# Halving the first four and the last two expert units of a decoder layer, with new order tables

## The edit

The first four units run for tokens 0 to 255 and then for tokens 256 to 511, the last two likewise; a halved unit has both of its products in one PSUM bank. All stages of the expert layer now stand in the order lists. Seven of the eight last fillers of TensorE are gone; one stays. A tiny SiLU (`table`) is put on ScalarE ahead of B2.15. Units no longer use banks bQ and bO, and a piece waits for the last user of its bank. In the lists a piece is a number from 20 on, an expert from 40 on. The lists of the attention stages are also changed in many places; their last lines are shown.

```diff
-EARLY_UP = 2
 FUSED = 2
+FIRST_HALVED, LAST_HALVED = 4, 2
+UNIT, EXPERT, ROUTE = 20, 40, 60
...
-WARM_LAST = 2
...
-        "C1.13 A5.15 C2.13 B2.14 B1a.15 C3.13 E1.12 B1b.15 C1.14 C2.14 B2.15 C3.14 C1.15 fill.0 E1.13 C2.15 C3.15 "
-        "E1.14 ahead.14 ahead.15 E1.15 fill.1 fill.2 fill.3",
...
+        "A4b.15 B1b.14 C2.13 A5.15 C3.13 B2.14 B1a.15 C1.14 B1b.15 C2.14 E1.12 C3.14 B2.15 E1.13 C1.15 up.20 C2.15 "
+        "fill.0 E1.14 C3.15 up.21 up.22 up.23 E1.15 route.60 route.61 up.24 up.25 up.26 up.27 down.40 up.28 up.29 "
+        "down.41 up.30 down.42 up.31 up.32 down.43 up.33 up.34 up.35 down.44 up.36 up.37 up.38 down.45 up.39 up.40 "
+        "up.41 down.46 down.47 down.48",
     "ACT":
...
-        "A5.15 C2.13 B2.14 B1a.15 B1b.15 E1.12 C2.14 B2.15 E1.13 C2.15 E1.14 split_hi.15 E1.15",
...
+        "B2.14 B1a.15 B1b.15 C2.14 E1.12 table.61 B2.15 E1.13 C2.15 silu.20 E1.14 silu.21 split_hi.15 silu.22 E1.15 "
+        "silu.23 silu.24 silu.25 hi.43 silu.26 hi.44 hi.45 silu.27 hi.46 silu.28 tanh.60 silu.29 silu.30 hi.47 "
+        "silu.31 silu.32 silu.33 silu.34 silu.35 silu.36 silu.37 silu.38 silu.39 silu.40 silu.41",
     "DVE":
...
-        "A4b.15 M1.15 M2.15 C1.13 C4.12 D.12 C3.13 C4.13 C1.14 C3.14 E1.12 C4.14 D.13 C1.15 D.14 E1.13 C3.15 C4.15 "
-        "E1.14 D.15 E1.15",
...
+        "A4b.15 M1.15 M2.15 C3.13 C4.13 D.12 D.13 C1.14 C3.14 C4.14 E1.12 E1.13 D.14 C1.15 gate.20 C3.15 C4.15 "
+        "gate.21 E1.14 D.15 E1.15 gate.22 top.60 gate.23 gate.24 gate.25 gate.26 gate.27 gate.28 two.60 weights.60 "
+        "weigh.40 gate.29 weigh.41 gate.30 gate.31 gate.32 gate.33 weigh.42 gate.34 gate.35 gate.36 weigh.43 gate.37 "
+        "weigh.44 gate.38 gate.39 weigh.45 gate.40 gate.41",
     "POOL":
...
-        "rs_after.13 rs_after.14 rs_after.15 split_lo.15",
...
+        "select_a.15 select_b.15 rs_after.14 rs_after.15 split_lo.15 lo.43 lo.44 lo.45 acc.40 acc.41 lo.46 lo.47 "
+        "acc.42 acc.43 acc.44 acc.45",
...
-        def up_banks(u):
-
-            return (bQ, bO) if u == 2 else (bS[u % 2], bT[u % 2])
+        half_banks = (bS0, bS1, bT0, bT1)
+        E_UNITS = E * FC
+        whole, halves = slice(0, N), (slice(0, N // 2), slice(N // 2, N))
+        first, last = range(FIRST_HALVED), range(E_UNITS - LAST_HALVED, E_UNITS)
+        PIECES = ([(u, t) for t in halves for u in first]
+                  + [(u, whole) for u in range(FIRST_HALVED, E_UNITS - LAST_HALVED)]
+                  + [(u, t) for t in halves for u in last])
+
+        def piece_banks(i):
+
+            u, t = PIECES[i]
+            if t == whole:
+                return (bS[u % 2], bT[u % 2])
+            if u in last:
+                return (half_banks[u % 2 + 2 * (t == halves[1])],)
+            return (half_banks[u % 4],)
+
+        def up_out(i, w):
+
+            t, banks = PIECES[i][1], piece_banks(i)
+            return banks[w][:, :] if t == whole else banks[0][:, w * N // 2:(w + 1) * N // 2]
+
+        def last_user(i):
+
+            return max((k for k in range(i) for b in piece_banks(k) if b in piece_banks(i)), default=None)
+
+        def pieces_of(u):
+
+            return [i for i, (v, _) in enumerate(PIECES) if v == u]
+
+        def gated(u, tokens=slice(0, N)):
+
+            return max(i for i in pieces_of(u) if PIECES[i][1] in (whole, tokens) or tokens == whole) + 1
...
-                if n == STEPS - 1:
-                    warm(WARM_LAST)
...
-            def up(u, tokens):
-
+            def up(k):
+
+                i = k - UNIT
+                u, tokens = PIECES[i]
                 e, f = u // FC, u % FC
+                if i == 0:
+                    pe.wait_ge(hT_low, EARLY_ROUTED)
+                    pe.wait_ge(s_max, level(s_max, STEPS - 1))
+                elif i == 2:
+                    pe.wait_ge(exp_done, level(exp_done, STEPS - 1))
+                elif i == FIRST_HALVED:
+                    pe.wait_ge(hT_low, STREAMS)
                 if f == 0:
                     pe.wait_ge(w13_split, e + 1)
+                if last_user(i) is not None:
+                    pe.wait_ge(g_done, last_user(i) + 1)
                 for w in range(2):
-                    o = up_banks(u)[w][:, tokens]
-                    if u >= 3:
-                        pe.wait_ge(g_done, u - 1)
                     c = (2 * e + w) * F + f * P
-                    mm(o, w13_hi[:, c:c + P], hT_hi[:, tokens], start=True, stop=False)
-                    mm(o, w13_lo[:, c:c + P], hT_hi[:, tokens], start=False, stop=False)
-                    if u == 0 and tokens.stop == N:
-                        pe.wait_ge(hT_low, STREAMS)
-                    t = mm(o, w13_hi[:, c:c + P], hT_lo[:, tokens], start=False, stop=True)
-                    if tokens.stop == N:
-                        t.then_inc(up_done, 1)
+                    mm(up_out(i, w), w13_hi[:, c:c + P], hT_hi[:, tokens], start=True, stop=False)
+                    mm(up_out(i, w), w13_lo[:, c:c + P], hT_hi[:, tokens], start=False, stop=False)
+                    mm(up_out(i, w), w13_hi[:, c:c + P], hT_lo[:, tokens], start=False, stop=True).then_inc(up_done, 1)

             def E1(n):


                 if kind_of(n) == ROPE:
                     j = stream_of(n)
-                    if n == STEPS - 1:
-                        warm(WARM_LAST)
-                        pe.wait_ge(gate_done, 2)
-                        pe.wait_ge(res, level(res, n))
-                        for i in range(EARLY_ROUTED):
-                            router(i)
                     pe.wait_ge(h_done, level(h_done, n))
                     pe.wait_ge(k_evac, level(k_evac, STEPS - 1))
                     if j:
                         pe.wait_ge(hT_low, level(hT_low, n - 1))
                     nc.tensor.transpose(bQ[:, cols(j)], H2[:, j, :], ident[:, :]).then_inc(hT_done, 1)

-            def ahead(n):
-
-                u = n - (STEPS - EARLY_UP)
-                if u >= 0:
-                    pe.wait_ge(hT_low, EARLY_ROUTED)
-                    pe.wait_ge(s_max, level(s_max, STEPS - 1))
-                    pe.wait_ge(exp_done, level(exp_done, STEPS - 1))
-                    up(u, first_tokens)
+            def route(k):
+
+                if k == ROUTE:
+                    pe.wait_ge(gate_done, 2)
+                    pe.wait_ge(res, level(res, STEPS - 1))
+                for j in (range(EARLY_ROUTED), range(EARLY_ROUTED, STREAMS))[k - ROUTE]:
+                    router(j)
+
+            def down(k):
+
+                e = min(k - EXPERT, LAST)
+                part = None if e < LAST else k - EXPERT - LAST
+                if e == 0:
+                    pe.wait_ge(w2_ld, 16)
+                pe.wait_ge(g_done, max(gated(u, whole if part is None else halves[part]) for u in range(FC * e, FC * e + FC)))
+                if e >= 2 and not part:
+                    pe.wait_ge(yw_done, e - 1)
+                for j in range(STREAMS) if part is None else range(2 * part, 2 * part + 2):
+                    for f in range(FC):
+                        t = mm(y_of(e, j), G[(FC * e + f) % 4][:, cols(j)],
+                               w2_f[:, (e * FC + f) * P:(e * FC + f + 1) * P], start=(f == 0), stop=(f == FC - 1))
+                    if j == STREAMS - 1 or e == LAST and j >= 1:
+                        t.then_inc(y_ready, 1)

...
-            def down(e):
-
-                pe.wait_ge(g_done, FC * (e + 1))
-                if e >= 2:
-                    pe.wait_ge(yw_done, e - 1)
-                for j in range(STREAMS):
-                    for f in range(FC):
-                        t = mm(y_of(e, j), G[(FC * e + f) % 4][:, cols(j)],
-                               w2_f[:, (e * FC + f) * P:(e * FC + f + 1) * P], start=(f == 0), stop=(f == FC - 1))
-                    if j == STREAMS - 1 or e == LAST and j >= 1:
-                        t.then_inc(y_ready, 1)
-
-            pe.wait_ge(w2_ld, 16)
-            pe.wait_ge(hT_high, STREAMS)
-            for u in range(n_units):
-                up(u, other_tokens if u < EARLY_UP else slice(0, N))
-                if u == 1:
-                    for j in range(EARLY_ROUTED, STREAMS):
-                        router(j)
-                if u % FC == FC - 1 and u // FC >= 1:
-                    down(u // FC - 1)
-            down(E - 1)
...
+            def table(_):
+                nc.scalar.activation(table_set[:, :], idle_b[:, 0:1], ACT.Silu)
+
+            def silu(k):
+
+                i = k - UNIT
+                act.wait_ge(up_done, 2 * i + (1 if PIECES[i][1] == whole else 2))
+                if i >= 2:
+                    act.wait_ge(g_done, i - 1)
+                o = up_out(i, 0)
+                nc.scalar.activation(sg[i % 2][:, 0:o.shape[1]], o, ACT.Silu).then_inc(silu_done, 1)
+
...
+            def gate(k):
+
+                i = k - UNIT
+                u, tokens = PIECES[i]
+                dve.wait_ge(silu_done, i + 1)
+                dve.wait_ge(up_done, 2 * i + 2)
+                if u >= 4:
```

(174 more changed lines are left out.)

## The computation

```python
x = x + jnp.einsum('bso,ho->bsh', attn, wo)
h = _rmsnorm(x, ln2_w).reshape(-1, HID)
logits = jnp.einsum('th,eh->te', h, gate_w)
...
for e in range(E):
    w1 = w13[e, :FFN]
    w3 = w13[e, FFN:]
    g = jax.nn.silu(h @ w1.T) * (h @ w3.T)
    out = out + jnp.einsum('tf,hf->th', g, w2[e]) * wfull[:, e:e + 1]
return x + out.reshape(B, S, HID)
```

## The kernel as it stood

| what | before |
| --- | --- |
| time, median of 3 runs | 148.37 us (147.58 to 148.5) |
| profiled execution | 147.51 us, span 145.8 us on its slowest core |
| spans of the eight cores | 143.7 to 145.8 us |
| PE busy | 130.8 us (90%) |
| PE weight load busy | 96.6 us (66%) |
| DVE busy | 97.8 us (67%) |
| ACT busy | 82.2 us (56%) |
| POOL busy | 75.2 us (52%) |
| PE's share of the chain that ended last | 66% |
| DVE's share of that chain | 21% |

### Its profile

The page is one execution under the profiler, slowest core; times in us unless marked ns, Lnnn a source line. Parts: engine busy times, 40 slices in busy tenths (PEclk is TensorE's granted clock), DMA queues, the critical chain, the costliest instruction groups (busy, mean ns, idle before and its releaser), DMA issues.

```text
span 145.8 us, 2721 instructions; the slowest of 8 cores (143.7 to 145.8 us)
## 1 busy us (share of the span) xinstructions
PE 130.8 (90%) x907; PEld 96.6 (66%) x907; DVE 97.8 (67%) x307; ACT 82.2 (56%) x178; POOL 75.2 (52%) x129
## 2 busy tenths in 40 slices
PE   6899999899949999899999988968999999999940
PEld 2467667566529788787845445436888888889930
DVE  5049857897995668969899978446286355424592
ACT  2675898679832797686685747833673234312100
POOL 8627836494978370740354807765430654463311
PEclk9999999999995999999999999999999999999995
DMA  2779998400002200000000000000000000000002
GB/s 78 146 145 156 325 272 276 111 1 0 0 0 77 64 8 4 0 0 4 2 0 0 4 0 2 0 0 0 4 0 0 0 0 4 0 0 2 0 0 72
DMA packets 6999, 6.41 MB, mean 44 GB/s; under 512 B 1159, under 2 KB 6730, under 8 KB 6730
## 3 DMA queue, kind: packets, MB, share of 16 engines
q1 hardware_dynamic: 6552, 5.95, 16.3%
q10 hardware_dynamic: 434, 0.30, 0.7%
HBM read 4.93 MB, written 0.26 MB: 36 GB/s over the span
## 4 chain that ended last, share of the span: by engine, by line
PE 66%; DVE 21%; issue 4%; ACT 3%; DMA 3%; POOLq 1%; POOL 0%; ACTq 0%; DVEq 0%
PE bank L722 9%; DVE negmax L948 8%; PE bank L672 5%; PE bank L676 5%; PE bank L673 5%; PE bank L578 5%; PE bank L606 4%; PE bank L624 4%; PE bank L636 3%; PE bank L577 3%; PE bank L602 3%; PE bank L470 3%; PE bank L619 3%; PE bank L551 3%; DMA mask_f<-mask_in 3%
## 5 line engine op out<-in xcount | busy, mean ns | idle before, releaser
L948 DVE TENSOR_REDUCE negmax<-bank 128x4 f32<-128x512 f32 x48 | 30.8, 683 | 3.2 <-PE bank L578 3.0
L848 ACT ACTIVATE PT<-bank 128x512 f32<-128x512 f32 x48 | 26.1, 597 | 9.7 <-PE bank L606 5.7
L1182 POOL TENSOR_SCALAR_AFFINE_SELECT PT<-PT 128x512 f32<-128x512 f32 x32 | 19.8, 643 | 11.2 <-ACT PT L848 11.0
L1109 DVE TENSOR_TENSOR G<-sg,bank 128x512 f32<-128x512 f32 x16 | 11.0, 687 | 16.4 <-PE bank L676 14.0
L886 ACT ACTIVATE sg<-bank 128x512 f32<-128x512 f32 x16 | 9.5, 597 | 18.8 <-PE bank L676 18.8
L741 ACT ACTIVATE Qs<-bank 128x512 fp32r<-128x512 f32 x24 | 14.3, 600 | 8.7 <-PE bank L587 4.8
L578 PE MATMUL bank<-KD,Qs 128*128 128x512 f32 x32 | 17.0, 581 | 0.0
L1203 POOL TENSOR_TENSOR rs_post<-rs_post,tab 128x2 f32<-128x2 f32 x8 | 5.7, 707 | 19.7 <-DVE rs_post L1019 19.7
L722 PEld LDWEIGHTS bank<-w_f,G 128*128 128x128 f32 x128 | 15.4, 191 | 0.6
L722 PE MATMUL bank<-w_f,G 128*128 128x128 f32 x128 | 15.4, 275 | 0.0
L672 PE MATMUL bank<-hT_hi,w_hi 128*128 128x512 f32 (+1 forms) x36 | 14.0, 390 | 0.0
(11 more groups left out here) (168 smaller groups left out, 287.8 us busy)
## 6 DMA issues: line engine op xcount, KB each, us to landing
w_f<-w_in SPq DMA_DIRECT2D x1, 2048.0 KB, 11.7
w_f<-w_in SPq DMA_DIRECT2D x1, 1024.0 KB, 15.0
KCD<-KC SPq DMA_DIRECT2D x16, 64.0 KB, 2.4
XLT<-xT_in SPq DMA_DIRECT2D x4, 64.0 KB, 3.3
CLT<-cT_in SPq DMA_DIRECT2D x4, 64.0 KB, 3.2
XL<-x SPq DMA_DIRECT2D x4, 64.0 KB, 4.2
out<-fin SPq DMA_DIRECT2D x4, 64.0 KB, 1.6
Wckv<-w_crosskv ACTq DMA_DIRECT2D x1, 128.0 KB, 4.1
```

The source lines that it names most:

```text
L848: nc.scalar.activation(PT[turn(n)][c][:, :], bT[c % 2][:, :], ACT.Exp, scale=SCALE).then_inc(exp_done, 1)
L948: V.tensor_reduce(negmax[turn(n)][:, c, :], v3(bS[c % 2][:, :], P), AX.X, ALU.max, negate=True).then_inc(s_max, 1)
L1182: G_.affine_select(out=pt, in_=pt, pattern=[[0, 4], [1, P]], compare_op=ALU.is_ge, fill=0.0, base=0, channel_multiplier=-1).then_inc(causa ...
```

## Timing with the edit

New time over old: 0.9728, so faster.

The changed kernel took 143.78 us (median of 4 runs, 143.49 to 145.41) beside 148.28 us for the kernel before (4 runs, 147.58 to 148.5). The ratio is 0.9728 with a 95% interval of 0.9661 to 0.9795: 4.5 us less, three times what was forecast. In some executions of every kernel single cores fall behind by 2 us or more; the ratios leave the worst of these executions out, so a ratio need not be the quotient of the two times given.

The account below looks back on a forecast made before the run. TensorE was taken to bound the kernel from 104 to 138 us, with the gain ahead of that. The terms -1.53 + 0.2 + 0.2 gave about -1.1, with 0.3 us more gained -1.4 us: 147.0 us, range 145.2 to 148.7.

Parts of the forecast that it names:

- the reordered attention lists I take as neutral: Attention stages: the changed order lists were taken as neutral, with no term in the sum.
- Fillers become work: TensorE's wait for the last sequence, ahead of 104 us: up to 1.53 us of filling becomes real work.
- Costs of the table load and of the gate products: Early table load before the attention copy, and two gate products ahead of VectorE's last h: 0.2 us lost each.
- the 0.3 us that I added for short waits: Short idle waits that the pieces can also cover: a further 0.3 us gained.
- The tail unchanged: Behind 138 us: 8 us of mostly VectorE and GpSimd stays, its two groups of tokens being already separate.
- The way to a slower kernel: VectorE's attention work in the last sequences: three 0.72 us waits give about 149.2 us; slower by over 1%: 0.15.

## Looking back

### Why the prediction was wrong

The forecast was 147.0 us in a range of 145.2 to 148.7; measured were 143.78 us. The direction was right, the size was not.

**The step that failed: "the reordered attention lists I take as neutral."** They were the main cause. With the change's attention lists and the expert stage as before, the kernel took 144.83 us beside 147.88 (ratio 0.9819, 0.9742 to 0.9897), and its last `down` ended 2.9 us earlier, of 4.2 us in the whole change.

About 2.0 us of that lie between 40 and 49 us, and their mechanism is shown. In the kernel before, GpSimd made the low part of an expert's weights and cleared a key tile at 40 to 43 us, just when VectorE had to finish the scores' row maximum for the next step. VectorE's subtraction took 1.29 us instead of 0.25 and its 16-column cast 1.71 us instead of 0.18; TensorE idled 2.18 of 6 us, and behind it its granted clock fell to 1.2 GHz for a while on five of eight cores (0.75 on average over 44 to 50 us on core 3). With only these two GpSimd stages moved to other places of the list in the old kernel, the time went from 147.88 to 145.04 us (ratio 0.9816, 0.9729 to 0.9904), and the median span from 145.2 to 141.6 us. With only the clearing moved, as the change does, the cast was back to 0.17 us, the lead at this place was 2.9 us and the median span 142.35 us. With a clearing that no one needs put back at that place, the span went up again by 1.4 us. Two parts make up the 3.6 us: the idle 2.18 us, and the fallen clock. Between the row maxima on either side of this place the five cores whose clock fell (0, 1, 3, 4 and 7) lost 1.2 to 1.5 us against cores 2, 5 and 6, which kept it. The changed kernel moves only the clearing, but its VectorE also comes to the cast and the subtraction earlier, at 38.2 and 38.9 us, where they took 0.18 and 0.73 us.

The rest is open. The change's lists had won another 1.3 us before 40 us and lost 0.7 us behind 49 us, and no run says by which entries.

The signs were in the profile from the start: TensorE had 7.53 us of work and a granted clock of 0.83 between 40 and 50 us, and the clock row has a 5 in one slice of the body. I looked only at the stage that the description named, and treated the lists as a change of order. An order list that decides which engines run side by side has a cost, and the change moved a clearing ahead in GpSimd's.

The Trainium skill, "SBUF — State Buffer", section "Who interferes with whom", says that VectorE and GpSimd share one pair of ports under an exclusive lock: a VectorE instruction in a two-port mode, which a cast can enter, contends with GpSimd, and a VectorE instruction with two SBUF inputs contends with a GpSimd instruction that reads SBUF, and whoever starts first blocks the other for the whole instruction. The traces agree in each case: the cast beside a clearing took 1.71 and 1.53 us and ended 0.03 and 0.04 us behind it, the subtraction (two SBUF inputs) beside a GpSimd subtraction took 1.29 us, and beside a clearing, which reads nothing, 0.26 us. That the cast ran in a two-port mode no trace shows by itself; its times fit it.

**Fillers become work: right.** I expected 1.53 us of removed fillers to be won once four half units stood ready, as TensorE bounds the expert stage. From the last attention transposes to the first `down` the changed kernel needed 9.33 us and the old one 10.99, so 1.66 us. Two more kernels with the halved units needed 9.31 us, four more with the old units 10.99 to 11.01. TensorE stayed busy in all 32.00 us from 104 to 136 on the slowest core. Only 1.2 us of the 1.66 reached the end of the last `down`: on cores 4 to 7 the granted clock was 0.81 to 0.85 from 112 to 118 us, and they took 0.7 to 1.1 us longer for the same matmuls. Nothing in the forecast stood for that.

**Costs of the table load and of the gate products, 0.2 us each: small, as said, and not separated.** The load of 1.28 us came to stand on the chain ahead of the attention copy, and TensorE idled 0.43 us before the transposes that needed it; yet from the last row maximum to these transposes the changed kernel took 8.05 us, the old one 8.28. The gate products do stand ahead of the last h on the chain: the one before it took 0.42 us. I did not run the kernel without them, and the 0.3 us that I added for short waits was not measured by itself.

**The tail unchanged: right.** From the end of the last `down` to the end of the span were 5.8 us both before and after (medians). I had called its 8 us work of mostly VectorE and GpSimd; the table has 4.83 us for VectorE, 1.98 for TensorE and 1.43 for GpSimd.

**The way to a slower kernel**, new waits in VectorE's attention work in the last sequences, did not come: the 8.05 and 8.28 us above hold that stretch. VectorE did lose time in the attention work, but in the old lists, and by held instructions rather than by waits: against the shortest record of the same line and shape, its stretched operations lost 6.24 us on core 3 before and 2.76 us after.

The halved units by themselves are not shown to make the kernel faster. The expert stage of the change on the old attention lists took 148.12 us beside 147.88 (ratio 0.9989, 0.9945 to 1.0033): it won the 1.7 us, but in this combination a copy of 0.60 us on ScalarE stood ahead of one that TensorE needed, which cost 0.8 us on six cores and, with the clock, 2.0 us on two. With the two GpSimd stages moved as well it took 144.88 us beside the 145.04 us of the two moves alone, a difference within the noise. Only the 1.66 us of the stretch itself are shown, and spans of 140.5 to 141.2 us on the three cores that kept their clock there, against a median of 141.6 us with the two moves alone. The change's lists were not at their best either: with the two moves alone the last row maximum ended at 85.31 us, in the changed kernel at 86.28. Whether the two together would be faster was not run.

### What to carry to other kernels

When a diff changes order lists, look for VectorE operations whose record is much longer than the shortest of the same line, and see what GpSimd ran beside them; such a time is not listed as idle or as a wait. Then look at what TensorE did behind it: a gap costs itself and, if the granted clock falls, more (here 2.18 us, and 1.2 to 1.5 us on top). Put GpSimd's clearings and conversions that have slack where VectorE reads PSUM or reduces: row maxima were never held here. Judge a description's headline change only after every slice of the profile with a low clock has been explained.

### What the runs showed of the hardware

- The length of the VectorE instruction doesn't matter: a cast of 16 columns (0.18 us) was held for 1.5 us.
- Row maxima from PSUM were never held: the 48 of them took 683 ns on average in the kernel before and 682 ns after, whatever GpSimd did beside them.
- The GpSimd instruction was not longer for the meeting: 1.26 us for the low weights and 1.81 us for the clearing, with or without a VectorE instruction behind it.
- The same 2.18 us of idle time on TensorE was followed by a lower granted clock on five cores and not on cores 2 and 6 (core 5 ran 1.8 us later and kept its clock too); in the kernels where the idle time at that place was 1.3 us or less no core's clock fell.
- Two waits of 0.71 and 0.57 us with 0.8 us of work between them, alike on all eight cores, were followed by a lower granted clock on two cores in one kernel and on five in another; after one wait of 0.71 us at that place (kernel before) or one of 1.05 us (changed kernel) it fell on none.
- On cores 4 to 7 of the changed kernel the granted clock was 0.81 to 0.85 from 112 to 118 us, though TensorE was busy in all of it, and it was back at 1.00 from 120 us with TensorE still busy; cores 0 to 3 kept 1.00. In the profiles of the other seven kernels no core's clock fell between 104 and 136 us. No run here shows why.
